# A gated attention and expert block on one core: projections put at other half-steps, maxima computed 28 ahead and moved by ScalarE's queue, weights loaded at other places

## The chip, the cores and the metric

The kernel runs on one NeuronCore of one Trainium2 chip. The metric is the device time of one execution in microseconds. The kernel before was timed three times: 561.0, 563.9 and 566.3 us, median 563.9.

## The reference, cut to what matters

There are B=4 batches of S=512 tokens, D=256 features, 16 heads of 16 features, 4 experts of 1024 hidden units. All is float32.

```
# first part: gated "linear" cross attention, no softmax
q = layernorm(x) @ wq + bq; k = ctx @ wk + bk; v = ctx @ wv + bv     (split into heads)
q = q * gqw;  gq = sum over tokens of q
gk = sum over tokens of (k * gq * gkw)
x = x + tanh(g_xattn) * ((v * gk + q) @ wo + bo)
# second part: softmax attention and routed experts
src = layernorm(x)
q, k, v = src @ Wq + bq, src @ Wk + bk, src @ Wv + bv               (split into heads)
attn = softmax(q k^T * 0.25) @ v                                    (16 heads, 512 x 512)
y = layernorm(src + attn @ Wo + bo, ln1)
expert = floor(y @ router_w + router_b) mod 4                       (per token)
f = relu(y @ W1[expert] + b1[expert]) @ W2[expert] + b2[expert]
out = x + tanh(g_ffn) * layernorm(y + f, ln2)
```

## The kernel before, in words

The program has three stages. A **lead** does batch 0's projections in the order of the list LEAD (L257). The **attention loop** covers all four batches. A **tail** (tail_pool, tail_act, tail_dve, tail_pe) computes the routing and then walks over slots of 256 tokens, one expert at a time, with indirect loads and stores. The change touches the lead and the loop.

The loop counts in half-steps u, from BEGIN=-54 to END=256. Each batch has 64 half-steps, which is 4 groups of heads of 16 half-steps. In a pair of half-steps TensorE issues for each of the two (L938 to L942) one block of scores `score(u)` (L900, `sc` or `side`, 128x512) and one block `score_for_maxima(u + AHEAD)` (L888, `amax`, 128x512) for a group that comes later. ScalarE takes the exponential of a score block into `probs` (L593). VectorE takes the row maxima of an `amax` block (L741). Every fourth half-step, five later, TensorE multiplies four blocks of `probs` with V (L912, `pv`).

The maximum enters the scores through the matmul: rows 48 and 49 of the stack `QS` hold its negative (high and low part), so `score` contracts 50 rows and `score_for_maxima` 48. When the 16 maxima blocks of a group are done, VectorE makes `mneg` and transposes it into `mT` (L745 to L750). `move_maxima` on SP's queue (L335) stores `mT` to DRAM, waits for the store, and loads the rows back into `QS` by two DMAs. `score` waits for that at the first half-step of a group (L894, m_loaded).

The stacks `QS` and `KS` are filled on SP's queue. For batch b > 0, q and k are evicted into `HL` (ScalarE L585 the high part, VectorE L687 the low part), stored by store_qk (L307) to DRAM and read back by load_stack (L329, L332) as 12 DMAs for each half of group 0 together, or for each later group. `score_for_maxima` waits for them at the first block of a group (L882). Batch 0's first two pairs are copied from `HL` by load_parts (L314), six by ScalarE's queue (L605). A fresh stack group may be loaded only after the scores of the same group of the batch before (wait on sc_full, L324).

In the same loop the projections of the next batch run between score blocks ("side work"). Tables give the half-step of each, relative to the first half-step of the batch it belongs to: BLOCKS for TensorE (cT and xT are transposes of context and input, gv two small products, V, Q, Y the first part's projections, sT the transposes of src, q, k, v and O those of the second part), EVICT for ScalarE, VECTOR for VectorE, GPSIMD for GpSimd, QUEUE for SP. FIRST_LAYERS and SECOND_LAYERS give the half-step at which SP issues a piece of W1 (8 pieces of 512 KB) or W2 (8 of 512 KB). `at(table, u)` returns what is due. The order of the instructions on each engine is that of u. Nothing else ties an engine to u: each runs on until a semaphore stops it. SP, which has no work of its own, runs ahead until one of its waits.

Side work shares two PSUM banks (`side`); a block waits for the eviction of the bank's last user. The residual load and the LayerNorms' reciprocal square roots are on GpSimd. From u=202 GpSimd also splits W1 and W2 of the first experts into high and low parts (SPLITS).

## Time and profile before

| what | value |
|---|---|
| runs timed | 561.0, 563.9, 566.3 us |
| the profiled execution's own time | 571.15 us |
| its span, first to last instruction | 569.2 us |
| mean granted clock of TensorE | 0.880 |
| busy PE / DVE / ACT / POOL | 480.3 / 388.4 / 243.6 / 207.6 us |
| DMA moved | 54.99 MB, mean 97 GB/s |
| heads' maxima (L741) | 256 of 677 ns |
| exponentials (L593, into probs from sc) | 232 of 596 ns |

PE is TensorE's matmuls, PEld its weight loads, DVE is VectorE, ACT is ScalarE, POOL is GpSimd, SP the queue engine; a "q" behind a name (SPq, ACTq) marks the engine's DMA issues, which do not count as busy. A granted clock of 1.00 is 2.4 GHz, 0.50 is 1.2 GHz. Idle time is put down to what ended it. Matmul ends are modelled, so a busy TensorE is not one at its peak.

### The profile page before, as it was taken

Reading aid. Unit: us, or ns where it says so; the run is one execution under the profiler, and the core shown is the slowest. Engines: PE = TensorE matmul, PEld = TensorE weight load, DVE = VectorE, ACT = ScalarE, POOL = GpSimd, SP = SyncE. Lnnn points to the kernel's source line nnn. Section 1 sums busy time; section 2 is a strip of 40 time slices with the busy share of each in tenths; the row PEclk is TensorE's granted clock in tenths of the full one; section 3 lists DMA queues with packets and bytes.
Section 4 is the critical chain, followed back from the end, with each engine's and each line's share of the span. In section 5 each row is a group of like instructions: output and inputs, shape, how many; then the busy total and the mean of one; then the engine's idle time right before and its main releaser. Section 6 shows DMA issues by size and latency. Waiting matters only on the chain. (4 is left out here: it accounts for less than half of the span.)

```text
span 569.2 us, 8313 instructions
## 1 busy us (share of the span) xinstructions
PE 480.3 (84%) x2535; PEld 279.6 (49%) x2535; DVE 388.4 (68%) x871; ACT 243.6 (43%) x483; POOL 207.6 (36%) x273
## 2 busy tenths in 40 slices
PE   4985999989999999999998798972399998988970
PEld 2643443334333345334342243222399888988960
DVE  4555499784578998778889678729965555554651
ACT  1121017553344655344656544583054554543620
POOL 3163005030003413403404329542445555555551
PEclk9997599995798997898999777697579999998985
DMA  7638431654064552352774840020111111211220
GB/s 219 130 98 273 121 48 40 224 164 99 0 122 89 203 185 70 91 130 52 169 223 123 183 129 2 2 76 1 63 31 55 55 62 43 62 42 54 62 53 15
DMA packets 40126, 54.99 MB, mean 97 GB/s; under 512 B 12685, under 2 KB 24475, under 8 KB 40092
## 3 DMA queue, kind: packets, MB, share of 16 engines
q1 hardware_dynamic: 34272, 38.37, 26.2%
q0 software_dynamic: 5328, 15.74, 8.8%
q10 hardware_dynamic: 492, 0.47, 0.3%
q8 instruction: 16, 0.26, 0.2%
q14 instruction: 18, 0.15, 0.1%
HBM read 36.73 MB, written 17.83 MB: 96 GB/s over the span
## 5 line engine op out<-in xcount | busy, mean ns | idle before, releaser
L741 DVE TENSOR_REDUCE mx<-amax 128x1 f32<-128x512 f32 x256 | 166.4, 677 | 53.4 <-PE amax L888 53.2
L593 ACT ACTIVATE probs<-sc 128x512 f32<-128x512 f32 x232 | 128.2, 596 | 166.5 <-PE sc L900 163.8
L888 PE MATMUL amax<-KS,QS 48*128 48x512 f32 x256 | 110.4, 516 | 10.1 <-DVE mx L741 6.1
L900 PE MATMUL sc<-QS,KS 50*128 50x512 f32 x232 | 96.8, 494 | 11.1 <-ACT probs L593 8.3
L900 PEld LDWEIGHTS sc<-QS,KS 50*128 50x128 f32 x232 | 39.0, 201 | 104.7 <-issue 50.0
L888 PEld LDWEIGHTS amax<-KS,QS 48*128 48x128 f32 x256 | 43.8, 204 | 30.2 <-DVE mx L741 18.8
L1256 PE MATMUL amax<-W_hi,hid_hi 128*128 128x256 f32 x160 | 48.0, 300 | 4.5 <-DVE hid_lo L1156 4.2
L531 POOL TENSOR_TENSOR an<-av,rec 128x256 f32<-128x256 f32 x16 | 10.2, 639 | 101.7 <-DVE rec L730 101.6
L1256 PE MATMUL amax<-W_hi,hid_lo 128*128 128x256 f32 x160 | 46.7, 292 | 0.0
L1256 PE MATMUL amax<-W_lo,hid_hi 128*128 128x256 f32 x160 | 46.6, 291 | 0.0
L912 PE MATMUL pv<-probs,V1b 128*32 128x512 f32 x256 | 40.8, 714 | 0.5 <-ACT probs L593 0.5
L429 POOL TENSOR_SCALAR var_eps<-mv 128x4 f32<-128x4 f32 x12 | 2.8, 236 | 101.1 <-DVE mv L624 101.1
L1073 ACT ACTIVATE t_a<-sc,b_col 128x256 f32<-128x256 f32 x40 | 19.4, 485 | 44.1 <-PE sc L1246 44.1
L912 PE MATMUL pv<-probs,V1a 128*32 128x512 f32 x256 | 37.5, 659 | 0.2 <-ACT probs L593 0.2
L1012 POOL DMA_INDIRECT out_dram<-slot_z,ids_now x22 | 24.2, 1098 | 35.4 <-DVE slot_z L1196 32.0
L1256 PEld LDWEIGHTS amax<-W_hi,hid_hi 128*128 128x128 f32 x160 | 32.1, 201 | 6.7 <-DVE hid_lo L1156 6.3
L826 PE MATMUL side<-xcT,w_first 128*128 128x512 f32 x52 | 34.1, 766 | 0.0
L1246 PE MATMUL sc<-slot_xT,W_hi 128*128 128x256 f32 x160 | 31.3, 291 | 1.5 <-DVE slot_xT L1150 1.5
L1256 PEld LDWEIGHTS amax<-W_lo,hid_hi 128*128 128x128 f32 x160 | 32.1, 201 | 0.0
L1256 PEld LDWEIGHTS amax<-W_hi,hid_lo 128*128 128x128 f32 x160 | 32.0, 200 | 0.0
L1156 DVE TENSOR_TENSOR hid_lo<-t_a,hid_hi 128x512 fp32r<-128x512 f32 x40 | 27.0, 690 | 5.8 <-ACT hid_hi L1074 5.2
L1246 PEld LDWEIGHTS sc<-slot_xT,W_hi 128*128 128x128 f32 x160 | 25.9, 199 | 1.9 <-issue 1.9
(223 smaller groups left out, 908.5 us busy)
## 6 DMA issues: line engine op xcount, KB each, us to landing
qk_dram<-HL SPq DMA_DIRECT2D x16, 512.0 KB, 4.0
QS<-qk_dram SPq DMA_DIRECT2D x90, 64.0 KB, 3.1
KS<-qk_dram SPq DMA_DIRECT2D x90, 64.0 KB, 3.1
W_sb<-in_L_ffn_W SPq DMA_DIRECT2D x8, 512.0 KB, 4.4
xc<-in_x SPq DMA_DIRECT2D x4, 512.0 KB, 3.6
xc<-in_ctx SPq DMA_DIRECT2D x4, 512.0 KB, 4.7
x_dram<-xc POOLq DMA_DIRECT2D x4, 512.0 KB, 3.5
res_dram<-t_a POOLq DMA_DIRECT2D x4, 512.0 KB, 3.9
```

The lines of the kernel that those rows point to most:

```text
L531: nc.gpsimd.tensor_tensor(an[:, :, g % 2, :], av_v[:, :, 0:DH], rec[:, :].unsqueeze(2).broadcast_to([P, S // 32, DH]), ALU.mult).then_inc( ...
L593: nc.scalar.activation(probs[:, n % 8, c * 512:(c + 1) * 512], score_bank(u)[:, :], ACT.Exp, scale=SCALE).then_inc(exp_done, 1)
L741: nc.vector.reduce_max(mx[:, to:to + 1], amax[m % 3][:, :], AX.X).then_inc(max_done, 1)
L826: last = nc.tensor.matmul(bank[:, :], w[:, k, c * P:(c + 1) * P], src[:, k, :], start=(k == 0), stop=(k == KD - 1))
L888: nc.tensor.matmul(amax[m % 3][:, :], QS[rows, pair, chunk * P:(chunk + 1) * P], KS[rows, pair, :], start=True, stop=True).then_inc(A_full, 1)
L900: nc.tensor.matmul(score_bank(u)[:, :], KS[rows, pair, kc * P:(kc + 1) * P], QS[rows, pair, :], start=True, stop=True).then_inc(sc_full, 1)
L912: last = nc.tensor.matmul(pv[32 * hh:32 * hh + 32, :], V1[b % 2][:, kc, 8 * c + pair, :], probs[:, (2 * r + hh // 2) % 8, c * 512:(c + 1) ...
L1012: nc.gpsimd.indirect_dma_start(out_rows, bass.IndirectOffsetOnAxis(ap=ids_now[:, a:a + 1], axis=0), slot_z[:, a, :], None, bounds_check=NT ...
L1073: nc.scalar.activation(hid[:, q % 2, f % 2, :], hid_bank[f % 4], ACT.Relu, bias=bias)
L1156: nc.vector.tensor_tensor(low, hid[:, q % 2, :, :], high.bitcast(fp32), ALU.subtract).then_inc(hid_split, 1)
L1246: last = nc.tensor.matmul(hid_bank[f % 4], w, slot_xT[:, xp, k, :], start=((k, (xp, wp)) == steps[0]), stop=((k, (xp, wp)) == steps[-1]))
L1256: last = nc.tensor.matmul(amax[a][:, 0:D], (hid_hi, hid_lo)[xp][:, f, a * P:(a + 1) * P], w, start=(f == 0 and (xp, wp) == PARTS[0]), stop ...
```

## The change: what it does

- BLOCKS, EVICT, VECTOR and GPSIMD give other half-steps. The chain of the next batch from cT to k starts about six earlier; v moves from -36..-32 to -2..5, also for batch 0, whose v leaves the lead. O with its statistics, dot products and normalisation moves from 72 to 87, except for batch 2 (LAST_OUT=15), where it stays at 72.
- AHEAD goes from 24 to 28.
- move_maxima leaves SP. ScalarE's queue issues the store at half-step 16g-11 (`store_maxima`) and, after a wait on the store, the two loads at 16g-6 (`load_maxima`), both behind the exponential of that half-step.
- FIRST_LAYERS and SECOND_LAYERS give other half-steps. QUEUE has the stores and stack loads of q and k six half-steps earlier, stack 1 four and stack 2 seven.
- In the lead, load_tokens(1) is issued three DMAs earlier.
- Semaphore values and waits are adapted. weighted_values waits for each half of v by itself.

```diff
...
         UNITS = 16 * G
-        AHEAD = 24
+        AHEAD = 28
         PV_AFTER = 5
...
-        BLOCKS = {-92: ("cT", 0, 0), -90: ("cT", 1, 0), -89: ("xT", 0, 0), -88: ("xT", 1, 0), -82: ("gv", 0, 0),
-                  -81: ("V", 0, 0), -80: ("V", 0, 1), -78: ("Q", 0, 0), -77: ("Q", 0, 1), -76: ("V", 1, 0), -74: ("V", 1, 1), -73: ("Q", 1, 0), -72: ("Q", 1, 1),
-                  -68: ("Y", 0, 0), -66: ("Y", 0, 1), -65: ("Y", 1, 0), -64: ("Y", 1, 1), -50: ("sT", 0, 0), -49: ("sT", 1, 0),
-                  -46: ("q", 0, 0), -45: ("q", 0, 1), -44: ("q", 1, 0), -42: ("q", 1, 1), -41: ("k", 0, 0), -40: ("k", 0, 1), -38: ("k", 1, 0), -37: ("k", 1, 1),
-                  -36: ("v", 0, 0), -34: ("v", 0, 1), -33: ("v", 1, 0), -32: ("v", 1, 1), 72: ("O", 0, 0), 74: ("O", 0, 1), 75: ("O", 1, 0), 76: ("O", 1, 1)}
-        EVICT = {-91: ("cT", 0), -89: ("cT", 1), -88: ("xT", 0), -87: ("xT", 1), -49: ("sT", 0), -48: ("sT", 1),
-                 -44: ("q", 0), -41: ("q", 1), -39: ("k", 0), -36: ("k", 1)}
-        VECTOR = {-103: (("x", 0),), -101: (("x", 1),), -100: (("x", 2),), -98: (("x", 3), ("x", TT)),
-                  -93: (("scale", 0),), -92: (("scale", 1),), -91: (("scale", 2), ("scale", 3)), -88: (("cT", 0),), -86: (("cT", 1),), -81: (("gv", 0),),
-                  -79: (("V", 0),), -76: (("Q", 0),), -73: (("V", 1),), -71: (("Q", 1),), -65: (("Y", 0),), -64: (("x1", 0),), -62: (("x1", 1),),
-                  -63: (("Y", 1),), -61: (("x1", 2),), -60: (("x1", 3), ("x1", TT)), -56: (("src", 0), ("src", 1)), -54: (("src", 2), ("src", 3)),
-                  -43: (("q", 0),), -40: (("q", 1),), -38: (("k", 0),), -35: (("k", 1),), -33: (("v", 0),), -31: (("v", 1),),
-                  75: (("O", 0),), 76: (("r", 0),), 77: (("O", 1),), 78: (("r", 1),), 79: (("r", 2),), 80: (("r", 3), ("r", TT)),
-                  81: (("dot", 0),), 83: (("dot", 1),), 86: (("dot", 2),), 96: (("dot", 3),), 111: (("xn", 0), ("xn", 1)), 113: (("xn", 2), ("xn", 3))}
-        VECTOR.update({16 * g + 18 + i: ((part, g),) for g in range(G) for i, part in ((0, "av"), (1, "rec")) + (((4, "aT"),) if g % 2 else ())})
-        QUEUE = {-117: ("load", 0), -42: ("store", 0), -39: ("store", 1), -37: ("store", 2), -36: ("stack", (0, "q")), -34: ("store", 3),
-                 -31: ("stack", (0, "k")), -22: ("stack", (1,)), -6: ("stack", (2,)), 2: ("stack", (3,))}
-        QUEUE.update({16 * g - 8: ("maxima", g) for g in range(G)})
-        GPSIMD = {-98: "ln0", -90: "bias", -59: "ln1", -53: "x1", -47: "residual", 80: "ln2", 113: "xf"}
+        BLOCKS = {-98: ("cT", 0, 0), -96: ("cT", 1, 0), -95: ("xT", 0, 0), -93: ("xT", 1, 0), -92: ("V", 0, 0), -90: ("V", 0, 1), -88: ("gv", 0, 0),
+                  -86: ("Q", 0, 0), -84: ("Q", 0, 1), -82: ("V", 1, 0), -81: ("V", 1, 1), -79: ("Q", 1, 0), -78: ("Q", 1, 1),
+                  -74: ("Y", 0, 0), -72: ("Y", 0, 1), -70: ("Y", 1, 0), -68: ("Y", 1, 1), -56: ("sT", 0, 0), -55: ("sT", 1, 0),
+                  -52: ("q", 0, 0), -51: ("q", 0, 1), -50: ("q", 1, 0), -48: ("q", 1, 1), -47: ("k", 0, 0), -46: ("k", 0, 1), -44: ("k", 1, 0), -43: ("k", 1, 1),
+                  -2: ("v", 0, 0), 0: ("v", 0, 1), 3: ("v", 1, 0), 5: ("v", 1, 1)}
+        EVICT = {-97: ("cT", 0), -95: ("cT", 1), -94: ("xT", 0), -92: ("xT", 1), -55: ("sT", 0), -54: ("sT", 1),
+                 -50: ("q", 0), -47: ("q", 1), -45: ("k", 0), -42: ("k", 1)}
+        VECTOR = {-109: (("x", 0),), -107: (("x", 1),), -106: (("x", 2),), -104: (("x", 3), ("x", TT)),
+                  -99: (("scale", 0),), -98: (("scale", 1),), -97: (("scale", 2), ("scale", 3)), -94: (("cT", 0),), -92: (("cT", 1),), -87: (("gv", 0),),
+                  -86: (("V", 0),), -83: (("Q", 0),), -79: (("V", 1),), -76: (("Q", 1),), -71: (("Y", 0),), -70: (("x1", 0),), -69: (("x1", 1),),
+                  -67: (("Y", 1),), -66: (("x1", 2),), -65: (("x1", 3), ("x1", TT)), -61: (("src", 0), ("src", 1)), -60: (("src", 2), ("src", 3)),
+                  -49: (("q", 0),), -46: (("q", 1),), -44: (("k", 0),), -41: (("k", 1),), 1: (("v", 0),), 6: (("v", 1),)}
+        for g in range(G):
+            VECTOR.update({16 * g + 18 + i: ((part, g),) for i, part in ((0, "av"), (1, "rec")) + (((4, "aT"),) if g % 2 else ())})
+        QUEUE = {-116: ("load", 0), -48: ("store", 0), -45: ("store", 1), -43: ("store", 2), -42: ("stack", (0, "q")), -40: ("store", 3),
+                 -37: ("stack", (0, "k")), -26: ("stack", (1,)), -13: ("stack", (2,)), 2: ("stack", (3,))}
+        M_STORE, M_LOAD = -11, -6
+        GPSIMD = {-104: "ln0", -96: "bias", -64: "ln1", -58: "x1", -52: "residual"}
         GPSIMD.update({16 * g + 20: ("an", g) for g in range(G)})
-        FIRST_LAYERS = {14 + 14 * i: i for i in range(E * KD)}
+        OUT_BLOCKS = {87: ("O", 0, 0), 89: ("O", 0, 1), 91: ("O", 1, 0), 92: ("O", 1, 1)}
+        OUT_VECTOR = {90: (("O", 0),), 91: (("r", 0),), 92: (("r", 1),), 94: (("O", 1),), 95: (("r", 2),), 96: (("r", 3), ("r", TT)),
+                      102: (("dot", 0),), 104: (("dot", 1),), 105: (("dot", 2),), 107: (("dot", 3),), 109: (("xn", 0), ("xn", 1)), 111: (("xn", 2), ("xn", 3))}
+        OUT_GPSIMD = {96: "ln2", 111: "xf"}
+        LAST_OUT = 15
+        FIRST_LAYERS = {u: i for i, u in enumerate((10, 47, 59, 74, 111, 123, 203, 207))}
         EARLY = [(w, part) for w in (0, 1, 3) for part in range(2)]
         SPLITS = {202 + 4 * i: i for i in range(2 * 3)}
-        SECOND_LAYERS = {144 + 10 * i: i for i in range(2 * E)}
+        SECOND_LAYERS = {u: i for i, u in enumerate((174, 177, 186, 190, 211, 215, 219, 223))}
...
         LEAD = [("cT", 0), ("cT", 1), ("V", 0), ("xT", 0), ("xT", 1), ("V", 1), ("gv", 0), ("Q", 0), ("Q", 1), ("Y", 0), ("Y", 1),
-                ("sT", 0), ("sT", 1), ("q", 0), ("q", 1), ("k", 0), ("k", 1), ("v", 0), ("v", 1)]
+                ("sT", 0), ("sT", 1), ("q", 0), ("q", 1), ("k", 0), ("k", 1)]
         LEAD_BANK = {"cT": (0, 1), "V": (4, 5), "xT": (2, 3), "gv": (6,), "Q": (7, 0), "Y": (1, 2),
-                     "sT": (3, 4), "q": (5, 6), "k": (7, 2), "v": (0, 1)}
+                     "sT": (3, 4), "q": (5, 6), "k": (7, 2)}
...
             return [(b, table[u - b * UNITS]) for b in range(B) if u - b * UNITS in table and (b > 0 or u >= -8)]
+
+        def out_at(table, u):
+
+            return [(b, table[u + LAST_OUT * (b == B - 2) - b * UNITS]) for b in range(B - 1) if u + LAST_OUT * (b == B - 2) - b * UNITS in table]
...
-            def move_maxima(b, g):
-
-                sp.wait_ge(mT_done, b * G + g + 1)
-                sp.dma_start(m_dram[g % 2, :, :, :].rearrange("y a i -> a y i"), mT[:, g % 2, :]).then_inc(m_stored, 16)
-                sp.wait_ge(m_stored, b * 16 * G + 16 * (g + 1))
-                for c in range(2):
-                    sp.dma_start(QS[64 * c + 48:64 * c + 50, 2 * g:2 * g + 2, :].bitcast(fp32),
-                                 m_dram[g % 2, :, :, :].rearrange("(h u c k) a i -> c h u (k a i)", h=2, u=2, c=2)[c]).then_inc(m_loaded[g % 2], 16)
-
             load_tokens(0)
...
             load_parts("q", 0, 0)
+            load_tokens(1)
             sp.wait_ge(lo_done, 2)
             load_parts("q", 1, 0)
-            load_tokens(1)
             for r in range(2):
...
                             load_stack(b, *i)
-                    elif what == "maxima":
-                        move_maxima(b, i)
                 if u in FIRST_LAYERS:
...
             for u in range(BEGIN, END + OVER):
-                for b, what in at(GPSIMD, u):
+                for b, what in at(GPSIMD, u) + out_at(OUT_GPSIMD, u):
                     if what[0] == "an":
...
+            def store_maxima(g):
+
+                act.wait_ge(mT_done, g + 1)
+                wait(act, m_loaded[g % 2], 32 * (g // 2))
+                act.dma_start(m_dram[g % 2, :, :, :].rearrange("y a i -> a y i"), mT[:, g % 2, :]).then_inc(m_stored, 16)
+
+            def load_maxima(g):
+
+                act.wait_ge(m_stored, 16 * (g + 1))
+                pairs = slice(2 * (g % G), 2 * (g % G) + 2)
+                for c in range(2):
+                    act.dma_start(QS[64 * c + 48:64 * c + 50, pairs, :].bitcast(fp32),
+                                  m_dram[g % 2, :, :, :].rearrange("(h u c k) a i -> c h u (k a i)", h=2, u=2, c=2)[c]).then_inc(m_loaded[g % 2], 16)
+
             for task, i in LEAD:
...
                     probabilities(u)
+                if (u - M_STORE) % 16 == 0 and 0 <= u - M_STORE < END:
+                    store_maxima((u - M_STORE) // 16)
+                if (u - M_LOAD) % 16 == 0 and 0 <= u - M_LOAD < END:
+                    load_maxima((u - M_LOAD) // 16)
                 for b, (task, i) in at(EVICT, u):
...
                         dve.wait_ge(consts_ready, EARLY_CONSTS)
-                    wait(dve, dot_done, (b - 2) * (TT + 2))
+                    wait(dve, dot_done, (b - 3) * (TT + 2))
                     wait(dve, csum_done, b * 2 + i)
...
                         dve.wait_ge(mv_done[0], b * TT + TT)
+                        wait(dve, mv_done[2], (b - 2) * TT)
                     stats_of(b, 1, xin, i)
...
                     if i == 0:
-                        dve.wait_ge(mv_done[1], min(b + 2, B) * TT)
+                        dve.wait_ge(mv_done[0], min(b + 4, B) * TT)
+                        dve.wait_ge(mv_done[1], min(b + 3, B) * TT)
                     stats_of(b, 2, t_r, i)
...
                     if i == 0:
-                        dve.wait_ge(csum_done, min(b + 3, B) * 2)
+                        dve.wait_ge(csum_done, min(b + 4, B) * 2)
                         dve.wait_ge(consts_ready, CONSTS)
...
                     row_maximum(u + AHEAD)
-                for b, tasks in at(VECTOR, u):
+                for b, tasks in at(VECTOR, u) + out_at(OUT_VECTOR, u):
                     for task, i in tasks:
...
                 pe.wait_ge(exp_done, 4 * r + 4)
+                if g % G == 0 and kc % 2 == 0:
+                    pe.wait_ge(v_done, b * 2 + kc // 2 + 1)
                 if kc == 0:
-                    if g % G == 0:
-                        pe.wait_ge(v_done, b * 2 + 2)
                     wait(pe, av_done, g)
...
                     weighted_values(r // 4)
-                for b, (task, i, half) in at(BLOCKS, u):
+                for b, (task, i, half) in at(BLOCKS, u) + out_at(OUT_BLOCKS, u):
                     side_work(task, i, half, b)
...
```

## Rows read from the trace of the kernel before

**Rows 1.** The page, TensorE's granted clock in 40 slices of the span, in tenths

```profile
PEclk9997599995798997898999777697579999998985
```

**Rows 2.** The loop's busy us of PE, PEld, DVE, ACT, POOL; clock, DMA share, GB/s

```profile
82.50:378.00 295.50, 275.51 (x1289) 110.86 (x1292) 229.92 (x492) 152.76 (x284) 91.05 (x116) 0.88 0.42 114
```

**Rows 3.** Waits of TensorE from 80 to 380 us: total, times, longest

```profile
PE sc L900 <- ACT probs L593: 8.3, 20, 0.9
PE amax L888 <- DVE mx L741: 4.6, 10, 0.7
PE amax L888 <- DMA KS<-qk_dram: 3.4, 1, 3.4
PE sc L900 <- DMA QS<-m_dram: 2.8, 1, 2.8
```

**Rows 4.** TensorE's instructions in time: start, duration, line, [idle before <-releaser]

```profile
122.51 1.07 PE L912 MATMUL pv<-probs,V1a 128*32 128x512 f32 x8
...
129.12 0.80 PE L888 MATMUL amax<-KS,QS 48*128 48x512 f32 x2 [3.43 <-DMA KS<-qk_dram]
...
131.31 1.94 PE L912 MATMUL pv<-probs,V1a 128*32 128x512 f32 x8
...
318.73 0.50 PE L900 MATMUL sc<-QS,KS 50*128 50x512 f32 x1 [2.80 <-DMA QS<-m_dram]
```

**Rows 5.** Five shorter stretches of the loop, columns as in rows 2

```profile
128.00:148.00 20.00, 18.62 (x63) 8.30 (x67) 8.49 (x18) 5.63 (x11) 0.00 (x0) 0.52 0.29 71
...
300.00:316.00 16.00, 13.31 (x80) 4.33 (x80) 14.93 (x31) 10.74 (x21) 7.97 (x11) 1.00 0.41 120
320.00:332.00 12.00, 11.48 (x46) 3.88 (x38) 7.93 (x15) 4.70 (x9) 7.33 (x5) 0.50 0.87 163
...
216.00:232.00 16.00, 15.14 (x60) 7.06 (x61) 11.10 (x26) 6.17 (x14) 3.66 (x6) 0.68 0.31 85
...
344.00:372.00 28.00, 25.36 (x112) 8.65 (x111) 20.73 (x43) 14.82 (x29) 20.92 (x19) 0.70 0.01 2
```

**Rows 6.** SP's queue in time, in the same columns

```profile
106.46 0.55 SPq L338 DMA_DIRECT2D m_dram<-mT  x1
110.11 1.26 SPq L341 DMA_DIRECT2D QS<-m_dram  x2
...
117.94 0.43 SPq L384 DMA_DIRECT2D W_sb<-in_L_ffn_W  x1
118.41 0.51 SPq L307 DMA_DIRECT2D qk_dram<-HL  x1
124.70 2.64 SPq L332 DMA_DIRECT2D KS<-qk_dram  x6
...
311.41 0.55 SPq L338 DMA_DIRECT2D m_dram<-mT  x1
314.32 1.26 SPq L341 DMA_DIRECT2D QS<-m_dram  x2
```

**Rows 7.** Waits of SP's queue: total, times, longest

```profile
SPq L341 <- DMA m_dram<-mT: 26.6, 16, 3.1
```

**Rows 8.** VectorE in time: last maximum of a group, and its transpose

```profile
125.99 0.65 DVE L741 TENSOR_REDUCE mx<-amax 128x1 f32<-128x512 f32 x1
...
127.76 0.21 DVE L750 STREAM_TRANSPOSE mT<-mneg 128x32 f32<-128x32 f32 x1
```

**Rows 9.** The DMAs of the maxima, by line: duration ns min/median/max

```profile
L338 SPq DMA_DIRECT2D m_dram<-mT x16: 541/550/668, 75.5 to 364.9; - x16
...
L341 SPq DMA_DIRECT2D QS<-m_dram x32: 586/604/647, 77.8 to 367.5; - x32
```

**Rows 10.** TensorE, and SP, between lead and loop

```profile
41.15 3.62 PE L834 MATMUL side<-w_second,srcT 128*128 128x256 f32 x16
...
51.54 1.35 PE L821 MATMUL side<-ident,t_a 128*128 128x128 f32 x4 [5.33 <-DVE t_a L638]
...
41.58 0.93 SPq L293 DMA_DIRECT2D xc<-in_x  x1
```

## The prediction

> **What bounds the kernel now.** The first view is the page's line of TensorE's granted clock. It is at full speed for most of the span and falls to 5 to 7 tenths in several places of the middle, which is the attention loop [rows 1]. The second view is busy time by stretch. In the 295.5 us from the first score to the last, TensorE is busy for 275.51, VectorE for 229.92 and ScalarE for 152.76, at a mean clock of 0.88 [rows 2]. So the loop is TensorE's, VectorE is the next, and ScalarE has half its time free. With 256 half-steps a half-step takes 295.5/256 = 1.154 us. The 191 us behind the loop are the tail, which the change does not touch.
>
> The third view is TensorE's waits. It has only four kinds that matter, and two of them are single stalls on a DMA: 3.4 us for `KS` rows and 2.8 us for the maxima's rows in `QS` [rows 3]. The timeline places them. The first ends at 129.12, ahead of the first maxima block of batch 1; the second ends at 318.73, ahead of the first score of batch 3 (I counted the pairs of scores from 82.5 us) [rows 4].
>
> The stalls cost more than they last, since the clock goes with them. Eight products with V take 1.07 us before the first stall and 1.94 us after it [rows 4]. From 128 to 148 us the clock is 0.52 while TensorE is busy for 18.62 of 20 us; from 320 to 332 it is 0.50 at 11.48 of 12 [rows 5]. There are other low stretches with no DMA stall ahead of them, around 216 to 232 (0.68) and 344 to 372 (0.70) [rows 5].
>
> **Why the two stalls happen.** SP's queue tells the first. SP issues the store of `mT` at 106.46 and can go on to its loads only at 110.11, and until 111.37 it does nothing else, though a store of q was due. Then a 512 KB piece of W1 goes out at 117.94, directly ahead of the last store of k at 118.41, whose read back starts only at 124.70 [rows 6]. For the second stall: store at 311.41, loads from 314.32 to 315.58, and the score starts at 318.73 [rows 4, 6]. The path from `mT` to the score is thus 7.3 us, and the eight half-steps that it had were short there: this is the stretch without side work, where TensorE is busy for only 13.31 of 16 us at full clock [rows 5].
>
> **The change, part by part.** I take savings as negative.
>
> *The first stall.* The chain of k is issued six half-steps earlier and its rows are needed four earlier, which gives two half-steps or 2.3 us. Beside it, the maxima leave SP (4.9 us of blocking, 106.46 to 111.37) and no W1 piece lies ahead of the k store (it delayed the issue by 0.47 us and shared the engines with it, 6.3 us from issue to read). Together more than the 3.4 us missing. Between 0 and -3.4, I take **-3.4**.
>
> *The low clock behind it.* Work of 18.62 us at half speed is 9.3 us at full. With the 1.4 idle us kept, 20 us become 10.7, so -9.3 if the clock holds, 0 if it falls anyway. VectorE (8.49) and ScalarE (5.63) would not bound it [rows 5]. I take **-9.3**.
>
> *The second stall.* The last maximum is taken four half-steps earlier, the store follows at -11 and the loads at -6. At the pace of the light stretch (16 matmuls belong to four half-steps, so its 80 are 20 of them in 16 us, 0.8 us each) six half-steps are 4.8 us, against 1.26 us of issue and 2 to 3 us to land. Between 0 and -2.8, **-2.8**.
>
> *The low clock behind that.* 46 matmuls took 12 us; in the light stretch 80 took 16 us, so 46 take 9.2 there: -2.8. The other bound is half of TensorE's 11.48, -5.7 [rows 5]. The blocks differ in size, so I take **-4**.
>
> *v of batch 0.* Its 16 matmuls leave the lead (3.62 us) and enter the loop at -2..5, where TensorE is full: +3.6. In the lead they were partly cover for a wait of 5.33 us on `t_a` of batch 1 [rows 10]. That wait hangs on the load of x, which SP now issues three DMAs (about 1.9 us) before 41.58: -1.9. The sum is between +3.6 and -1.9, **+2**.
>
> *v of batch 3* moves from 156..160 into 190..197, the light stretch. It fills idle time (2.7 of 16 us) instead of full time: 0 to -3.6, **-1**. O of batches 0 and 1 moves within dense time: 0. What covers it is the 26 half-steps to the next use of `t_r`; if those went, the residual load on GpSimd would be late.
>
> *The maxima's issues on ScalarE.* A group costs 0.55 us for the store and two times 0.604 us for the loads, 1.76 us in all; 16 groups give 28 us [rows 9]. SP's issues cost nothing, ScalarE's stand before the next exponential. Two waits come with them. The store waits for `mT`, made 1.98 us after the start of the group's last maximum (125.99 to 127.97) [rows 8]; that maximum is two half-steps, 2.3 us, before the place of the store, so ScalarE waits little. The loads wait for the store, which took 26.6/16 = 1.7 us and at most 3.1 after its issue [rows 7]; they come five half-steps later, 4.0 us at the fast pace. Behind either wait stand the exponential of the next half-step and, through `exp_done`, the score two half-steps on. A pair of exponentials takes 1.2 of 2.3 us, so 1.21 us of issue just fits in the dense part (0.1 us a group), and costs about 1 us a group in the three or four light ones. Bounds 0 and +28, **+5**.
>
> *Four more maxima ahead* add about 4 x 0.68 us before the first score and take the same from the end: 0. *The spread of the side work* (35 blocks with no gap over four half-steps, before there were gaps of six to eight) may spare one of the other low stretches. By rows 5, 216 to 232 with clock 0.68 could give up to 5 us; 0 to -8 for all of them, **-2**. *Weights* cost nothing while the DMA is at 0.42 of its share, but SP is held back by its waits and not by u: without the maxima's waits, the six pieces from 203 on go out together once stack 3 of batch 3 is issued, near u=195.
>
> The sum is -3.4 - 9.3 - 2.8 - 4 + 2 - 1 + 5 - 2 = **-15.5**. The profiled execution took 571.15 us, 1.95 more than its span, so one like it would take 555.6. It is 7.25 us above the median of the runs, 563.9. Taken from the median the sum gives 548.4; the quicker runs may lack a low stretch already, so I give back 1.6 and forecast **550 us**.
>
> **Two rules of the skill.** That the low clock outlives its stall by 20 us of busy work is in rows 5. The Trainium skill (TensorE: Matmul & The Clock Gate, "What's actually happening") says that activity releases the throttle, so it should end soon after work resumes; by it most of the 9.3 and 4 us were never to be had, and the time would be that of rival 1. The trace disagrees after both stalls. The skill (DMA: Bandwidth & Descriptors, "Issuing engines are not separate DMA queues") also says that issuing from another engine saves only the sequencer's time. By it the move itself lands no sooner, and the sum, which counts no faster landing, stays.
>
> **The rivals.**
> 1. *The clock falls all the same.* The stalls go, but in a loop this full a new short gap takes the clock down elsewhere, or the burst of six W2 and W1 pieces holds up one maxima move near u=200. For it speak the low stretches that have no DMA stall [rows 5]; against it, that both long idle times had one. Then -3.4 - 2.8 remain, with -1, +2 and, say, 0 for the rest: about 563.9 - 5 = **559**.
> 2. *ScalarE's queue becomes the bound* (slower). The place is the two loads at 16g-6 and the store's wait at 16g-11. If all 1.76 us of a group reach TensorE, the term is 28 in place of 5: 563.9 - 15.5 + 23 = **571**. It decides once more than (15.5+5)/16 = 1.3 us a group reach TensorE, and 1% slower needs 1.6. For it speaks that TensorE waits on `probs` already 20 times [rows 3]; against it, that ScalarE is at 152.76 of 295.5.
> 3. *The spread does more.* The even timetable also frees the stretches at 216 and 344, half of whose low time is up to 13 us: about **538**.
> 4. *The change does not do what it says*, because the rows of k were not late for the reasons in rows 6 but for DMA bandwidth. Then only the second stall goes: about 558. I count it with rival 1.
>
> **How the numbers follow.** Forecast 0.47 (its own range 543 to 557), rivals 1 and 4 together 0.25 (range 555 to 566), rival 2 0.15 (566 to 580), rival 3 0.13 (534 to 543). From 536 to 566 some 2 in 10 are left out, mostly rival 2. About 1% either side of 563.9, 558.3 to 569.5, is what a measurement cannot tell from no change. Faster: 0.47 + 0.13 + 0.4 x 0.25 = 0.70. Within 1%: 0.6 x 0.25 + 0.2 x 0.15 = 0.18. Slower: 0.8 x 0.15 = 0.12.
>
> **What would show it.** Right: no wait of TensorE on `KS<-qk_dram` above 1 us, none on `QS<-m_dram`, a clock of 0.9 or more over the stretch at the start of batch 1, a loop of about 280 us, first score within 3 us of 82.5. Wrong: more TensorE waits on `probs` than 20, placed at 16g-6, or ScalarE idle on DMA `m_dram<-mT`; or a low clock of the same total with no stall behind it. If the first score comes more than 5 us later, the prologue's VectorE was the thing I missed.

## The result, and where the time went

The changed kernel took **586.6 us** (median of 10 executions, 575.4 to 594.4); the kernel before, run beside it, 565.2 (10 executions, 561.0 to 567.7). The ratio of the two is 1.0228, with a 95% interval from 1.0157 to 1.0300. (It compares each kernel's quick executions alone, those within 1.5% of its fastest, and for the changed kernel these are 2 of 12; so it is smaller than the ratio of the medians, 1.038.) The forecast was 550 with a range of 536 to 566: the sign was wrong, and the result lies above the range of rival 2 too (566 to 580).

The profiled execution of after took 584.8 us, with this span and mean clock:

```profile
core 0: 582.6 us, clock 0.887
```

The one profile of before that the prediction was built on took 571.15 us at a clock of 0.880, and it was not a typical execution. Over 78 executions of before in all studies here the mean clock is 0.896. So two profiles laid side by side hide a part of the loss. I use this accounting: an execution's time is its **clock term**, (1 - mean clock) x span, plus **the rest**. In means over all executions that have a clock on record, traced ones included:

| kernel | n | clock | clock term, us | rest, us | sum, us |
|---|---|---|---|---|---|
| before | 78 | 0.896 | 58.9 | 507.8 | 566.8 |
| after | 12 | 0.882 | 68.8 | 517.0 | 585.9 |

The executions of before scatter by 3.4 us in the rest (standard deviation). The loss of 19.1 us has two halves: +9.9 in the clock (95% interval 3.3 either way) and +9.2 in the rest (1.6 either way).

The split is a way of counting, and it gives the clock too much. Among the 78 executions of before, one microsecond more of clock term goes with only 0.53 us more of time, since the rest falls; among ten executions of `a_odd` below, the rest falls from 512.9 us at a clock of 0.912 to 501.7 at 0.857. And the two executions of after at a clock of 0.896 and 0.897, that of before, took 575.4 and 580.3 us. So by these two, more than half of the loss is there at the same clock. The clock term also scatters more, in most kernels by 4 to 11 us: a mean of four executions tells little of it, and a mean of ten is good to 4 to 7 us against before. The prediction had -13.3 for its two low-clock terms and -2.2 for everything else.

**The views of after.** First TensorE's waits over the loop (us in total, times, longest), against [rows 3]:

```profile
PE sc L917 <- ACT probs L590: 14.6, 29, 1.3
PE amax L905 <- DVE mx L758: 5.1, 6, 1.5
PE sc L917 <- DMA QS<-m_dram: 3.1, 2, 2.1
PE side L851 <- DVE aT L750: 2.7, 1, 2.7
```

The wait on `KS<-qk_dram` is gone. The wait on `QS<-m_dram` is not: 3.1 us where it was 2.8. And the scores now wait for `probs` 29 times and 14.6 us, where it was 20 times and 8.3 us. This was the sign named in advance for rival 2.

Then the loop and some of its stretches (busy us of PE, PEld, DVE, ACT and POOL; granted clock; DMA share; GB/s), against [rows 2, 5]:

```profile
79.30:388.70 309.40, 282.89 (x1289) 107.69 (x1288) 228.15 (x488) 152.69 (x283) 90.74 (x116) 0.89 0.36 108
120.00:140.00 20.00, 19.50 (x106) 8.15 (x104) 15.93 (x34) 10.71 (x22) 3.42 (x5) 0.91 0.32 87
143.00:151.00 8.00, 7.75 (x40) 2.85 (x40) 7.09 (x15) 4.33 (x8) 0.62 (x1) 1.00 0.51 142
304.00:328.00 24.00, 22.72 (x80) 7.77 (x84) 13.76 (x25) 9.89 (x18) 6.49 (x9) 0.51 0.52 144
388.70:582.00 193.30, 141.25 (x1057) 132.29 (x1057) 111.05 (x271) 80.52 (x180) 94.02 (x122) 0.88 0.15 44
```

The first score starts at 79.3 us (before 82.5), the last at 388.7 (before 377.5): the loop takes 309.4 us instead of 295.0. The tail behind it is nearly the same (193.3 against 191 us). The start of batch 1, the long low stretch of before, now runs at 0.91 and 1.00. But there is a new one: from 304 to 328 us the clock is 0.51 while TensorE is busy for 22.72 of 24 us.

The earlier first score can't be put down to the change. Three other kernels with the same lead, `a_spq`, `a_odd` and `a_load7` below, have it at 87.3, 88.1 and 87.4 us, and a fourth, `a_load4`, at 78.6. What differs is the granted clock ahead of it: from 51.5 us to the first score it is 0.81 in after and 0.85 in `a_load4`, but 0.64 in `a_odd`.

### The profile page after: what moved, and what is told of

Same layout as the page of the kernel before. It is cut to its first block and busy times, and to the rows that moved or that the text cites. A ratio compares the mean times of both kernels' runs of the same rounds, so it can differ in the third digit from the quotient of the medians.

```text
span 582.6 us, 8329 instructions
## 1 busy us (share of the span) xinstructions
PE 483.9 (83%) x2535; PEld 270.7 (46%) x2535; DVE 388.3 (67%) x871; ACT 243.5 (42%) x483; POOL 207.2 (36%) x273
## 5 line engine op out<-in xcount | busy, mean ns | idle before, releaser
L917 PE MATMUL sc<-QS,KS 50*128 50x512 f32 x232 | 98.2, 498 | 18.0 <-ACT probs L590 14.6
L1273 PE MATMUL amax<-W_lo,hid_hi 128*128 128x256 f32 x160 | 45.2, 283 | 0.0
L1273 PE MATMUL amax<-W_hi,hid_lo 128*128 128x256 f32 x160 | 45.2, 283 | 0.0
L929 PE MATMUL pv<-probs,V1a 128*32 128x512 f32 x256 | 40.2, 705 | 0.2 <-DVE av L744 0.2
L1273 PEld LDWEIGHTS amax<-W_hi,hid_hi 128*128 128x128 f32 x160 | 30.6, 191 | 8.1 <-DVE hid_lo L1173 7.4
L843 PE MATMUL side<-xcT,w_first 128*128 128x512 f32 x52 | 32.9, 730 | 0.0
L1273 PEld LDWEIGHTS amax<-W_hi,hid_lo 128*128 128x128 f32 x160 | 30.6, 192 | 0.0
L1273 PEld LDWEIGHTS amax<-W_lo,hid_hi 128*128 128x128 f32 x160 | 30.6, 191 | 0.0
L843 PE MATMUL side<-srcT,w_second 128*128 128x512 f32 x48 | 29.4, 697 | 0.3
```

Of the source, the lines that this page charges most:

```text
L843: last = nc.tensor.matmul(bank[:, :], w[:, k, c * P:(c + 1) * P], src[:, k, :], start=(k == 0), stop=(k == KD - 1))
L917: nc.tensor.matmul(score_bank(u)[:, :], KS[rows, pair, kc * P:(kc + 1) * P], QS[rows, pair, :], start=True, stop=True).then_inc(sc_full, 1)
L929: last = nc.tensor.matmul(pv[32 * hh:32 * hh + 32, :], V1[b % 2][:, kc, 8 * c + pair, :], probs[:, (2 * r + hh // 2) % 8, c * 512:(c + 1) ...
L1273: last = nc.tensor.matmul(amax[a][:, 0:D], (hid_hi, hid_lo)[xp][:, f, a * P:(a + 1) * P], w, start=(f == 0 and (xp, wp) == PARTS[0]), stop ...
```

## What ScalarE's place for the loads does

A part of the +9.2 in the rest can be read from the trace. This is ScalarE in after, around half-step 10 of batch 0 (start, duration, engine, line, operation, [idle before <-releaser]; ACTq is its DMA issues):

```profile
92.98 0.60 ACT L590 ACTIVATE probs<-sc 128x512 f32<-128x512 f32 x1 [2.98 <-PE sc L917]
92.99 1.24 ACTq L603 DMA_DIRECT2D QS<-m_dram  x2
94.28 0.60 ACT L572 ACTIVATE srcT<-side 128x512 f32<-128x512 f32 x1 [0.70 <-issue]
94.77 1.78 ACT L590 ACTIVATE probs<-sc 128x512 f32<-128x512 f32 x3
```

and TensorE:

```profile
93.63 0.50 PE L917 MATMUL sc<-QS,KS 50*128 50x512 f32 x1 [0.45 <-ACT probs L590]
93.64 0.50 PE L905 MATMUL amax<-KS,QS 48*128 48x512 f32 x1
95.42 0.50 PE L917 MATMUL sc<-QS,KS 50*128 50x512 f32 x1 [1.28 <-ACT probs L590]
```

The two issues take 1.24 us of the queue from 92.99. Behind them stands an eviction of the side work (`srcT`), and behind that the next exponential, which starts at 94.77, 1.19 us after the one before it has ended (92.98 + 0.60). The score two half-steps on needs its bank, and TensorE stands still for 1.28 us. The same wait, 1.3 us, is there at u = 13, 77 and 141, the same place of three batches. The waits of all half-steps 16g-3, which are the ones behind loads at 16g-6, add up to 7.2 us in this trace. In two kernels of the next section, with SP issuing the moves and with ScalarE loading one half-step later, those half-steps hold under 2 us.

## The experiments

All ratios are to the kernel before, timed beside it, and are taken as above. "Rest" and "clock term" are means over all executions, and the number of executions stands in brackets.

**Three parts of after taken back or held.** In `a_spq` SP does the moves again, at -12:

```diff
-        M_STORE, M_LOAD = -11, -6
+        M_MOVE = -12
...
+                if (u - M_MOVE) % 16 == 0 and 0 <= u - M_MOVE < END:
+                    move_maxima((u - M_MOVE) // 16 // G, (u - M_MOVE) // 16 % G)
```

> The changed kernel with the maxima moved by SP's queue again (issued 12 half-steps ahead of the group, as soon as the maxima are there). Theory Q, ScalarE's queue costs: its 48 issues are gone, the 1.3 us gaps of TensorE at the exponential behind the loads go, and the time falls by 8 us or more, from about 585 to 577 or less. Theory T, the timetable costs: 582 to 587, with the low clock at the sT and q blocks of each batch still there. Theory W, the weights' burst costs: SP's waits on the maxima pace the loads again, so the stall ahead of half-step 176 goes and the time falls by 5 to 12 us.

Measured: 578.3 us (4), ratio 1.026 [1.012, 1.040]; rest 510.4, clock term 68.2. The scores' waits on `probs` are those of before again:

```profile
PE sc L910 <- ACT probs L601: 8.3, 20, 0.6
PE sc L910 <- DMA QS<-m_dram: 4.6, 2, 3.7
PE amax L898 <- DMA KS<-qk_dram: 1.9, 1, 1.9
```

So the additional waits came with ScalarE's issues, and the rest is 6.6 us less than in after (6 either way, with four executions). But the kernel is still 2.6% slower than before: the issues are not the whole. The clock term does not come back with them as far as four executions can tell, which scatter by 10 us in it.

`a_oldw` puts both tables of weights back (`FIRST_LAYERS = {14 + 14 * i: i ...}`, `SECOND_LAYERS = {144 + 10 * i: i ...}`).

> The changed kernel with the weights loaded at the half-steps of before (14 apart from 14, 10 apart from 144). Theory W: the stall on the maxima at half-step 176 with its 20 us of low clock goes, 573 to 578. Theories Q and T: within 2 us of the changed kernel, since another load takes its place on the engines or none mattered.

Measured: 580.9 us (4), ratio 1.037 [1.024, 1.049]; rest 517.2, clock term 64.4. TensorE has no wait on `QS<-m_dram` left at u = 176. The rest is that of after to 0.2 us; the clock term is 4 less, within its scatter of 6. The forecast of theory W, 573 to 578, was missed. The waits behind the loads are there again, 6.8 us at the half-steps 16g-3.

`a_paced` keeps the new places, but makes SP wait for them:

```diff
+                if u in FIRST_LAYERS or u in SECOND_LAYERS:
+                    wait(sp, sc_full, u + 1)
```

> The changed kernel, with SP waiting for the score of the table's half-step before each piece of W1 or W2, so that the pieces really go out where the table has them. Theory W: no six pieces in one burst, none of the first four beside a maxima move except at 174 and 177 itself; if the late move at 176 comes from b2 and W2 issued early, the stall stays (the two issue at 174 to 177, the load at 170), so 583 to 587; if from bandwidth of any burst, 3 to 6 us less. Theories Q and T: no change within 2 us.

Measured: 583.8 us (4), ratio 1.030 [1.017, 1.044]. It settles nothing about the pacing, since the delayed pieces now meet the store of another group, and ScalarE stands behind that:

```profile
321.71 1.24 ACTq L605 DMA_DIRECT2D QS<-m_dram  x2
323.00 1.08 ACT L592 ACTIVATE probs<-sc 128x512 f32<-128x512 f32 x2 [4.56 <-issue]
```

A wait in front of a DMA on ScalarE is a wait of every exponential: 4.56 us here.

**ScalarE's queue on the kernel before.** `b_actq` is before with only the moves changed: `M_STORE, M_LOAD = -7, -2` on ScalarE.

> The kernel before with the maxima moved by ScalarE's queue, store at 7 half-steps ahead and loads at 2 ahead, all else unchanged. Theory Q: slower than 565 by 8 us or more, with TensorE waiting on the exponentials at the loads. Theory T: 560 to 570, the q stall of batch 1 shorter since SP is free, the maxima later by a few half-steps at each group (the loads at 2 ahead leave 2.3 us, which may make a stall at each group; then theory Q cannot be told by this run alone).

Measured: 600.1 us (4), the slowest of all; rest 521.4, clock term 78.4. The reason is not ScalarE's time but that the rows come too late:

```profile
PE sc L907 <- DMA QS<-m_dram: 26.9, 13, 3.6
PE sc L907 <- ACT probs L582: 7.7, 19, 0.7
```

With 24 maxima ahead, a store at -7 and loads at -2 leave no time. My edit moved the move later as well as to another engine, so it says nothing of the engine. `b_dummy` does: before, with two copies of 8 KB that nobody needs issued by ScalarE two half-steps ahead of each group.

```diff
+                if (u - (-2)) % 16 == 0 and 0 <= u - (-2) < END:
+                    for c in range(2):
+                        n = 2 * ((u - (-2)) // 16) + c
+                        act.dma_start(sink[n, :, :], ctx[0, 8 * n:8 * n + 8, :]).then_inc(sink_done, 16)
```

> The kernel before, all its moves on SP as they were, with two unneeded copies of 8 KB (input to a scratch tensor) issued by ScalarE's queue behind the exponential two half-steps ahead of each group; nobody waits for them. Theory Q1, the issue itself holds up the exponentials: 16 x 1.2 us of issues, of which half or more reaches TensorE, so +8 to +15 us, the part of the time outside the low clock up by as much. Theory Q2, only the waits and the lateness of the moved maxima cost: within 3 us of 565.

Measured: 570.8 us (10), ratio 0.995 [0.988, 1.001]; rest 509.9, clock term 60.1. TensorE waits for `probs` 8.9 us and 22 times. By the means of all executions it is 2.8 us slower, 4 either way. So what 32 issues on ScalarE cost, all together, can't be told from nothing. The issue by itself is cheap; what it costs depends on its place.

**The place alone.** `a_odd` is after with `M_LOAD = -5`, one half-step later.

> The changed kernel with the loads of the maxima one half-step later, at 16g-5 in place of 16g-6, so that ScalarE issues them behind the second exponential of a pair and not between the two. Theory P, the place of the loads is what costs: the waits of TensorE on probs ahead of half-steps 16g-3 (8 to 9 us in all, 1.3 us each in three batches) fall to the 1.5 us that the kernel with SP's moves has; the time falls by 6 to 10 us, to 576 to 580. Theory N, the number of issues on ScalarE costs, wherever they are: the waits move by one or two half-steps and stay, 583 to 588.

Measured: **570.8 us** (10), ratio 1.000 [0.994, 1.006]; rest 507.9, clock term 63.6. By the mean of all ten it is 571.5, 5.2 us above before (5 either way), so a part of the loss may be left. One number in the source gives back 15.8 us of the median. This is the largest effect in the study, and more than theory P had. TensorE's wait for `probs` is 8.8 us and 20 times, as in before. Around half-step 10 ScalarE now looks like this:

```profile
101.63 0.60 ACT L590 ACTIVATE probs<-sc 128x512 f32<-128x512 f32 x1 [2.81 <-PE sc L917]
102.03 0.61 ACTq L603 DMA_DIRECT2D QS<-m_dram  x1
102.13 0.59 ACT L572 ACTIVATE srcT<-side 128x512 f32<-128x512 f32 x1
102.60 0.60 ACT L590 ACTIVATE probs<-sc 128x512 f32<-128x512 f32 x1
102.67 0.60 ACTq L603 DMA_DIRECT2D QS<-m_dram  x1
```

The eviction is now ahead of the issues in the queue, and each issue runs beside an ACTIVATE. Nothing waits for them.

`a_mix` lets ScalarE move group 0 alone, and SP all others.

> The changed kernel with the first group's maxima moved by ScalarE's queue, which has no exponentials yet, and the other 15 groups' by SP. The first score comes at about 79 us in place of 87 (SP was still issuing stack rows then). Theory Q1: the loop keeps the pace that it has with SP, and the 8 us are kept: 570 to 573. If the start is paid back in the loop because TensorE is full there anyway: 576 to 579.

Measured: 580.6 us (4); rest 515.0 with a scatter of 8.6 over four executions. That is too wide to say anything of its rest; it waited 8.6 us for `QS<-m_dram`, up to 5.6 at once. Its first score does come at 80.4 us, as was expected. But that SP's queue made the late start of `a_spq` is not borne out: `a_odd`, where ScalarE moves group 0 too, starts at 88.1 us. Neither of the two ranges was met.

Two theories were left for the place -6: that an even distance puts the loads between the two exponentials of a pair, so that -4 should be as bad; or that the loads come too early or too late. `a_load4` and `a_load7` have `M_LOAD = -4` and `-7`.

> The changed kernel with the loads at 16g-4, an even half-step again, two later than in the change. Theory P, what costs is that the issues stand between the two exponentials of a pair: waits on probs of over 1 us again, now ahead of half-steps 16g-1, and 580 to 586. Theory L, the loads cost because they came too soon and ScalarE waited for the store: no such waits, 566 to 572, as at 16g-5.

> The changed kernel with the loads at 16g-7, an odd half-step, one earlier than in the change. Theory P: no wait on probs above 0.6 us from the loads, 568 to 574. Theory L: more waits than in the change, 585 to 595.

Measured: 573.5 us (4), ratio 1.018 [1.009, 1.026], rest 509.7; and 575.6 us (4), ratio 1.023 [1.013, 1.033], rest 512.3. First the waits of `a_load4`, then those of `a_load7`:

```profile
PE sc L917 <- ACT probs L590: 8.6, 21, 0.6
PE sc L917 <- DMA QS<-m_dram: 4.0, 3, 1.9
```

```profile
PE sc L917 <- ACT probs L590: 12.9, 23, 2.5
PE sc L917 <- DMA QS<-m_dram: 1.7, 1, 1.7
```

The parity theory falls: -4 is even and its waits are those of before. The other theory fails at -7, where it expected 585 to 595. At -7 the loads come early enough to wait for their own store in the light stretch (2.5 us at u = 188, 1.2 at u = 204). By the medians -6 is the worst of four neighbours: 575.6, 586.6, 570.8, 573.5 for -7, -6, -5, -4. The ratios of -7 and -6 are the same (1.023); their rests differ, 512.3 against 517.0. What is special to it in the traces is that in u mod 64 it falls on half-step 10, where the eviction of `sT` (-54) is also due and stands behind the loads. That covers u = 13, 77 and 141 (3.9 of the 7.2 us). It is argued from the three timelines; no run moved the eviction alone, so it is not shown, and for the smaller waits at the other 16g-3 it does not hold.

**Parts of the change alone.** `b_table` is before with the new timetable only, v's move out of the lead included (AHEAD 24, SP's moves, old weights); `b_neww` is before with the new places of the weights only; `a_odd_oldw` is `a_odd` with the old ones.

> The kernel before with the new timetable of projections alone: maxima 24 ahead on SP's queue, weights as before. Theory T, the timetable pulls the clock down: the mean clock is 0.88 to 0.89 in place of 0.90, and the time 572 to 580, with low stretches at the sT and q blocks of each batch. Theory Q alone: 562 to 568, since the rest is as before.

> The kernel before with the new places of the weights alone. The piece of W1 ahead of the last k store of batch 1 is gone: the stall on KS rows at half-step 40 gets shorter by 0.5 to 2 us, and if it falls below what takes the clock down, 5 to 10 us are saved: 555 to 562. If the weights are worth nothing: 562 to 568. If the late burst costs: 568 to 572, with a stall on the maxima near half-step 200.

> The same with the weights at the half-steps of before. Theory W, b1, b2 and four pieces of W2 in one go ahead of groups 11 and 12 make the maxima late: another 4 to 8 us less than the run with the loads at 16g-5 alone, 570 to 575, no wait on maxima above 1 us at half-steps 176 and 192. If the weights are worth nothing: the same as that run.

| kernel | us (n) | ratio, 95% | clock | clock term | rest |
|---|---|---|---|---|---|
| b_table | 573.4 (10) | 1.009 [1.004, 1.014] | 0.888 | 64.2 | 508.7 |
| b_neww | 571.4 (10) | 1.007 [1.002, 1.012] | 0.889 | 63.1 | 507.1 |
| a_odd_oldw | 569.9 (6) | 1.010 [1.004, 1.016] | 0.889 | 63.0 | 507.0 |

Each of the two parts makes the kernel slower by itself, by 0.7 to 0.9%, and neither shows it in the rest (within 1 us of before's 507.8): the clock term is 4 to 5 us above that of before, which is at the edge of what ten executions tell (5.4 and 4.3 us either way). They don't add up, since `a_odd`, which has both, is at 63.6. AHEAD=28 was never run by itself. Where the weights hurt is seen in SP's queue of `b_neww`:

```profile
300.14 3.19 SPq L392 DMA_DIRECT2D b_bc<-in_L_ffn_b  x1
303.38 1.08 SPq L394 DMA_DIRECT2D xc<-in_L_ffn_W  x2
304.50 0.56 SPq L338 DMA_DIRECT2D m_dram<-mT  x1
311.64 1.26 SPq L341 DMA_DIRECT2D QS<-m_dram  x2
```

and in TensorE behind it, at u = 192:

```profile
314.36 0.79 PE L900 MATMUL sc<-QS,KS 50*128 50x512 f32 x1 [6.14 <-DMA QS<-m_dram]
314.37 1.22 PE L888 MATMUL amax<-KS,QS 48*128 48x512 f32 x2
```

Two pieces of W2 go out 1.1 us ahead of the store of the maxima, and SP's wait for that store is up to 6.6 us, where [rows 7] had 3.1 at most. From 250 to 380 us (total, times, longest):

```profile
SPq L341 <- DMA m_dram<-mT: 17.7, 7, 6.6
```

In after the same pieces go out at 295.90, ahead of the loads at 297.35, and give the 2.12 us wait before u = 176 that begins the low stretch of 304 to 328 (in `a_oldw`, with the old weights, it is gone).

**The stalls alone.** This tests the two terms that carried the forecast. `b_w28` is before with one W1 piece moved off the last store of k, 28 to 35; `b_w1new` has all of W1 at the new places and W2 at the old; `b_nostall` also moves W2:

```diff
-        FIRST_LAYERS = {14 + 14 * i: i for i in range(E * KD)}
+        FIRST_LAYERS = {u: i for i, u in enumerate((14, 35, 42, 56, 70, 84, 98, 112))}
...
-        SECOND_LAYERS = {144 + 10 * i: i for i in range(2 * E)}
+        SECOND_LAYERS = {u: i for i, u in enumerate((144, 154, 164, 185, 196, 204, 212, 216))}
```

(the first table is that of `b_w28` too).

> The kernel before with one piece of W1 moved, from half-step 28 to 35, behind the last stack rows of batch 1. Theory S, that piece made the 3.4 us stall on KS rows: the stall falls below 1 us, the low clock behind it (15 to 20 us) goes, and the time falls by 5 to 11 us, to 556 to 562. If SP's wait on the maxima (4.9 us) made it: stall 2 to 3 us, low clock stays, 565 to 568.

> The kernel before with W1 at the changed kernel's half-steps and W2, b1 and b2 where they were. Theory W: the new places were bad only for b1, b2 and W2; the KS stall is gone as in the run with all new places (10.3 us for half-steps 40 to 48 in place of 19), the 6.1 us wait ahead of half-step 192 is not there: 555 to 562. If the run with all new places was slow for W1: 568 to 572.

> The kernel before with both of its DMA stalls gone: one piece of W1 from 28 to 35, the pieces of W2 from 174 on to 185, 196, 204, 212 and 216, behind the maxima of batch 3's first group. Theory K, the clock falls at some other place for each stall removed: the waits on KS and QS rows are below 1 us in the trace, but the mean clock stays at 0.896 and the time at 563 to 567. My prediction's view, that the low clock goes with the stalls: clock 0.91 or more, 548 to 558.

| kernel | us (n) | ratio, 95% | clock | clock term | rest |
|---|---|---|---|---|---|
| b_w28 | 566.2 (12) | 1.002 [0.998, 1.007] | 0.896 | 58.8 | 507.3 |
| b_w1new | 565.5 (12) | 0.997 [0.992, 1.002] | 0.894 | 59.8 | 505.4 |
| b_nostall | 564.7 (12) | 0.996 [0.992, 1.000] | 0.893 | 60.1 | 504.8 |

In `b_w28` the step worked as it was meant to. The half-steps 40 to 48 take 10.3 us, where they took 19.1, with no low clock in them. Here is that stretch, and one further on:

```profile
129.20:139.50 10.30, 9.43 (x57) 4.85 (x56) 9.13 (x21) 5.98 (x13) 2.49 (x4) 1.00 0.28 83
344.00:368.00 24.00, 23.46 (x96) 8.22 (x96) 17.39 (x38) 12.01 (x24) 16.03 (x15) 0.57 0.01 2
```

And yet the time is the same: 1.0022, at the same mean clock as before, 0.896. Theory S was right about the stall and wrong about the time; `b_w1new` missed its 555 to 562 in the same way. The stall's own 3.4 us are not seen either: the rest is 507.3, that of before timed beside it 506.8 (2 either way). The stall is no accident of one trace, since `b_dummy`, which keeps the weights of before, has it too (2.4 us at the same place, half-steps 40 to 48 in 17.1 us); in how many of the executions without a trace it stands is not known. In the trace of `b_w28` the clock is down from 344 to 368 us (0.57) while TensorE is busy for 23.46 of 24 us. `b_nostall` did not remove the second stall (2.9 us of wait are left), and its gain of 0.4% can't be told from none. Its name says what it was meant to do, not what it did.

## Why the prediction was wrong, step by step

**The low clock behind the stalls (-9.3 and -4): the step that failed.** I took a low stretch that follows a stall as the stall's own, to be had back with it. `b_w28` is that step alone: predicted -12.7 with the stall's own 3.4, measured between -1.3 and +3.7 us (the interval of its ratio). The stretch does go from its place, and as much low clock turns up elsewhere. The mean clock over all executions shows it (0.896 and 0.896), one timeline does not: two of the signs that I named for being right, no wait on `KS<-qk_dram` and a clock of 0.9 or more at the start of batch 1, did come in after, and the time was 19 us longer all the same. In after the term even has the other sign, +9.9 instead of -13.3, and in `b_table` and `b_neww` it is 4 to 5 above before. For the second stall alone there is no such run, since `b_nostall` did not remove it; `a_odd_oldw` has no wait on `QS<-m_dram`, and its mean clock is 0.889.

I had this as rival 1 and gave it, with rival 4, 0.25; its time, 559, was missed too. The Trainium skill (TensorE: Matmul & The Clock Gate, "What's actually happening") has activity release the throttle. On the rows it is not so here: in after TensorE is busy for 22.72 of 24 us at 0.51. What I drew from it, that most of the saving was never to be had, was right all the same.

**The maxima's issues on ScalarE (+5, bounds 0 and +28): mis-sized.** The mechanism was rival 2's, with its place: the loads at 16g-6 ahead of the next exponential. But I sized it by the light stretches (1 us a group) and let the dense part go at 0.1 us a group, since 1.21 us "just fits" into the idle time of a pair. I forgot what else ScalarE has in its queue there. In the dense part the eviction of `srcT` stands between the loads and the exponential, and there the 1.3 us waits are; that it makes them is argued, as said above. Measured: `a_odd` against after, 15.8 us of the median; by means 14.4, of which 9.2 in the rest (3 either way) and 5.2 in the clock (8 either way). With a good place the term can't be told from nothing (`b_dummy`, 2.8 us, 4 either way), so +5 was within reach for a place that the change did not choose. The effect of the place is 14.4/16 = 0.9 us a group, below the 1.3 that I set as the point from which rival 2 decides; after lands past rival 2's 571 because the savings that should have stood against it were not there.

**Weights at nothing: wrong.** Alone they cost 0.7% (`b_neww`), and W1 at its new places alone costs nothing (`b_w1new`, 0.997), so it is W2 or the two together. I saw only the burst of six behind u = 195 (it is there, at 327.65 to 330.8, and nobody waits). The two pieces that are seen to do harm are those of 174 and 177: in both kernels SP reaches them just ahead of a group of maxima.

**The second stall (-2.8): not gained.** It moved from u = 192 to u = 176: 2.12 us in after, 2.75 in `a_odd`, by those two weight pieces. With the old weights the wait there is gone (in `a_odd_oldw` there is one of 1.4 us on `KS` rows at u = 164). Four half-steps of lead bought nothing against a queue full of 1 MB.

**The first stall (-3.4): the mechanism right, the saving not found.** There is no wait on `KS` in after, and the last store of k has no W1 piece ahead of it. In `b_w28`, moving one W1 piece is enough to take the wait away. But its rest is not 3.4 us lower, so something else took the time up; what, stays open.

**v (+2 and -1) and the spread (-2).** The first score of after comes 3.2 us earlier and its half-steps 0 to 8 take 7.8 instead of 6.1 us, as far as one trace of each can tell: the first score of `b_w28`, whose lead is that of before, comes at 86.4, 4.0 later than in before, and by what the clock does ahead of the first score, see above. Taken all together, the rest of `a_odd` is 507.9 and that of before 507.8 (2.6 either way). All small terms, the stall's -3.4 included, came out at zero.

**The sum of the errors.** In means, the result is 585.9 and the forecast 550. The forecast started at 563.9, 2.9 below the mean of before, and gave back 1.6. The other 34.6 us are: 13.3 of low clock behind the stalls that did not come back; 14.4 for the place of the loads (9.2 of rest and 5.2 of clock, after against `a_odd`); 4.7 of clock in `a_odd` over before (7 either way), which I put down to the timetable and the weights; and 2.2 for all small terms (-2.2 predicted, 0.0 in `a_odd`). Together with 2.9 - 1.6 that is 35.9, the whole difference. The sum closes because it is made of differences of the same means; only the place of the loads and the clock behind the first stall were tested by a run of their own. Of the 9.2 us of rest, 5.8 are seen as waits for `probs` (14.6 against 8.8); the other 3.4 I have not located.

**What stays open.** Why the clock of `b_table` and `b_neww` is lower by 0.007 to 0.008, if it is (in the clock term, 5.3 and 4.2 us with an interval of 5.4 and 4.3 either way). Both have more wait on `QS<-m_dram` than before (11.7 and 8.6 us in their traces), but `a_odd` has 2.8, as before, and is at 0.888 too. And no kernel here is clearly faster than before.

## What to carry to other kernels

Before you count a low-clock stretch as a saving, take one small edit that removes the stall and look at the time and the mean clock over ten executions or more: here neither moved. A DMA issued from a computing engine can cost more through what stands behind it in that engine's queue than through its issue time: try the neighbouring places before you judge the move, since one half-step was worth 15.8 us here. When a queue loses a wait, everything behind it runs ahead, so look for what the transfers will meet at their new times.

## What the runs showed of the hardware

- Between 304 and 328 us of after the granted clock is 0.51, which is the lower of its two levels (1.2 of 2.4 GHz), with TensorE busy for 22.72 of 24 us; in the 4 us before it, at a clock of 1.00, it was busy for 1.89, with one wait of 2.12 us. From 344 to 368 of `b_w28` it is 0.57 at 23.46 of 24, with the DMA share at 0.01; in the 4 us before that, at 1.00, it was busy for 3.11.
- The start of the loop varies between kernels with the same lead, and the granted clock ahead of it with it. With the lead of before the first score comes at 81.9 us in `b_neww` and at 86.4 in `b_w28`. With that of after it comes at 78.6 in `a_load4` and at 88.1 in `a_odd`, at a granted clock of 0.85 and 0.64 from 51.5 us to the first score.
- The time gives back less than the clock term counts: 0.53 us of time for each microsecond of clock term over 78 executions of before, 0.81 over 12 of after.
- A store of the maxima issued 1.1 us behind two weight pieces of 512 KB kept its waiter for 6.6 us, against 1.7 on average in [rows 7] (26.6/16). The broadcast of `b_bc` holds SP's queue for 2.60 us in after and 3.19 in `b_neww`; an ordinary stack load takes 0.42.
